# Another static order for the local attention stage, with its search pipelined over four row tiles

### What does this kernel compute?

```python
def _sparse_global_attention(x, qkv_w, scale):
    q, k, v = jnp.split(x @ qkv_w, 3, axis=-1)
    scores = jnp.einsum('bsh,bth->bst', q, k) * scale
    k_sparse = max(1, int(seq_len * SPARSITY_RATIO))      # 102 of 1,024
    topk_vals, _ = jax.lax.top_k(scores, k_sparse)
    kth = topk_vals[..., -1:]
    probs = jax.nn.softmax(jnp.where(scores >= kth, scores, NEG_INF), axis=-1)
    return probs @ v

scale = HEAD_DIM ** (-0.5)
local_out  = _full_attention(x, local_qkv_w, scale)       # the same without the top_k
sparse_out = _sparse_global_attention(x, sparse_qkv_w, scale)
mem_out    = _memory_head(x, ...)
pred_out   = _prediction_head(x, ...)
attn = jnp.concatenate([local_out, sparse_out, mem_out, pred_out], axis=-1) @ warboss_w + warboss_b
x = x + ga * attn                                         # then a second norm and a routed FFN
```

### Which lines change?

The loops of the local stage on all four engines become fixed lists of steps, one list per iteration, written out for every iteration without a loop register. A step appears in iteration `i` for tile `i - 1`, `i - 2` or `i - 3`. Semaphores are split by batch, the guess is stored positive (ScalarE's `Sign` gets `scale=-1.0`), the last count has a semaphore and buffers of its own, and the negated maxima are made in one operation at the end.

```diff
+            def count(t, r):                                        # ScalarE
                 act.wait_ge(q["k_up"], t * 4 + (r + 2))
-                act.activation(ajunk, s_all[:, t, :], ACT.Sign, bias=col(kneg, t * 4 + r),
-                               accum_out=col(kcount, t) if r == 3 else ksum[:]).then_inc(q["k_cnt"], 1)
+                if r == 3 and t < NT:
+                    act.wait_ge(q["s_lo"], 1)
+                    if t >= 2:
+                        act.wait_ge(q["k_c3"], t - 1)
+                act.activation(under[:, t % 2, :] if r == 3 and t < NT else ajunk, s_all[:, t, :], ACT.Sign,
+                               scale=-1.0, bias=col(kguess, t * 4 + r),
+                               accum_out=col(kcount, t) if r == 3 else ksum[:]).then_inc(q["k_c3" if r == 3 else "k_cnt"], 1)
...
-            with act.Fori(1, NT) as i:
-                act.wait_ge(q["b_sn"], i * 2 - 1)
-                spread(i - 1)
-                local_exp(i, 0)
-                count(i - 1, 0)
-                turned_local(i - 1, 1)
-                local_sum_out(i - 1, 0)
-                count(i - 1, 1)
-                local_exp(i, 1)
-                count(i - 1, 2)
-                turned_local(i, 0)
-                local_sum_out(i - 1, 1)
-                count(i - 1, 3)
...
+            for i in range(0, NT + 3):        # each step under "if 0 <= i - d < NT", left out here
+                    local_sum_out(i - 3, 1)
+                    count(i - 3, 3)
+                if i == 0:
+                    memory_exp()
+                    local_exp(i - 1, 0)
+                    spread(i - 1)
+                    count(i - 1, 0)
+                    turned_local(i - 2, 1)
+                    local_exp(i - 1, 1)
+                    count(i - 1, 1)
+                    local_sum_out(i - 2, 0)
+                    turned_local(i - 1, 0)
+                    count(i - 1, 2)
...
             def keep(t):                                            # VectorE
                 dve.wait_ge(q["k_up"], t * 4 + 5)
-                dve.tensor_scalar(kguess[:], col(kneg, t * 4 + 3), -1.0, None, ALU.mult).then_inc(q["k_th"], 1)
-                dve.wait_ge(q["k_th"], t + 1)
-                dve.scalar_tensor_tensor(kwork, s_all[:, t, :], kguess[:, 0:1], s_all[:, t, :], ALU.is_lt,
+                dve.scalar_tensor_tensor(kwork, s_all[:, t, :], col(kguess, t * 4 + 3), s_all[:, t, :], ALU.is_lt,
                                          ALU.mult).then_inc(q["k_y"], 1)
...
             def local_scores(i, b):
-                n = i * 2 + (b + 1)
-                dve.wait_ge(q["b_sl"], n)
-                dve.wait_ge(q["b_el"], n)
+                dve.wait_ge(q[f"b_sl{b}"], i + 1)
+                if i > 0:
+                    dve.wait_ge(q[f"b_el{b}"], i)
...
+            for i in range(0, NT + 3):
+                    inverse_local(i - 3, 1)
+                    local_scores(i - 1, 0)
+                if i == 0:
+                    memory_shift()
+                    eight(i - 3, 1)
+                    move(i - 2, 2)
+                    sparse_scores(i - 1, 0)
+                if i == 1:
+                    memory_weights()
+                    local_out(i - 3, 1)
+                    threshold(i - 3)
+                    keep(i - 2)
+                    guess(i - 1)
+                    local_scores(i - 1, 1)
+                    local_out(i - 3, 0)
+                    move(i - 1, 0)
+                    sparse_scores(i - 1, 1)
+                if i - 1 == NT - 1:
+                    negated_maxima()
+                    inverse_local(i - 1, 0)
+                    eight(i - 2, 0)
+                    move(i - 1, 1)
+                    strike(i - 2)
...
             def local_scores(i, b):                                 # TensorE
-                pe.wait_ge(q["b_qs"], n + 2)
-                pe.wait_ge(q["b_el"], n + 1)
+                pe.wait_ge(q[f"b_qs{b}"], i + 1)
+                if b == 1:
+                    pe.wait_ge(q["b_el0"], i + 1)
+                elif i > 0:
+                    pe.wait_ge(q["b_el1"], i)
...
+            for i in range(1, NT + 3):
+                    local_product(i - 3, 0)
+                    local_product(i - 3, 1)
+                    local_scores(i - 1, 0)
+                    local_mixed(i - 3, 1)
+                    sparse_scores(i - 1, 0)
+                    local_turn(i - 2, 1)
+                    local_mixed(i - 3, 0)
+                    local_scores(i - 1, 1)
+                    sparse_scores(i - 1, 1)
+                    local_turn(i - 1, 0)
```

More of the change, by code:

```diff
@@ L136, in build @@
         et = sb("et", [P, 2, NT, P])
-        rl = sb("rl", [P, 2])
+        rl = sb("rl", [P, TT])
         rs = sb("rs", [P, TT])
@@ L151, in build @@
         kmove = sb("kmove", [P, 1])
-        kneg = sb("kneg", [P, 4 * TT])
-        kguess = sb("kguess", [P, 1])
+        kguess = sb("kguess", [P, 4 * TT])
+        silu = sb("silu", [P, 3, GRP])
+        under = silu[:, 0:2, :].rearrange("p a c -> p (a c)").bitcast(BF16).rearrange("p (a c) -> p a c", a=2)
+        sjunk = early[:, 16 * P:18 * P].bitcast(BF16)
         kcount = sb("kcount", [P, TT])
@@ L188, in build @@
         w2 = sb("w2", [P, E, FC, P])
-        silu = sb("silu", [P, 3, GRP])
         w13s = silu[:, 0:2, :]
@@ L216, in build @@
         a_xh a_tr a_hs a_pa a_qk a_gl a_pb a_ev mem_s mem_e mem_d
-        qs0 b_qs b_sl b_sc b_nm b_se b_sn b_el b_tr b_ev b_pv b_o4 b_pr b_rl b_no
-        k_abs k_cnt k_up k_u k_th k_y k_m1 k_r k_m2 thr_r k_good k_sum k_flag k_slow0 k_slow1
+        qs0 b_qs0 b_qs1 b_sl0 b_sl1 b_sc0 b_sc1 b_nm0 b_nm1 b_se0 b_se1 b_el0 b_el1 b_tr0 b_tr1 b_ev0 b_ev1 b_pv0 b_pv1 b_o40 b_o41 b_pr0 b_pr1 b_rl0 b_rl1 b_no0 b_no1 b_sn
+        k_abs k_cnt k_c3 k_up k_u k_y k_m1 k_r k_m2 thr_r k_good k_sum k_flag k_slow0 k_slow1
         t_e t_p t_tr t_ev t_pv t_rs t_o4 t_xm t_x1 t_st mt_tr mt_ev mt_pr mt_ad
@@ L326, in _ @@
                 pool.dma_start(dst, src).then_inc(q["l_pool"], 16)
-            pool.sem_inc(q["b_qs"], 2)
             pool.memset(routed_m[:, NT:NT + 1, :], 0.0).then_inc(q["cst"], 1)
@@ L337, in _ @@
                       allow_small_or_imprecise_dtypes=True).then_inc(q["cst"], 1)
-            pool.iota(krank[:], pattern=[[-2, 16]], base=2 * (KTOP - 1) - S, channel_multiplier=0,
+            pool.iota(krank[:], pattern=[[2, 16]], base=S - 2 * (KTOP - 1), channel_multiplier=0,
                       allow_small_or_imprecise_dtypes=True).then_inc(q["cst"], 1)
@@ L367, in _, with padded_queries @@
             pool.wait_ge(q["a_qk"], NT + 2)
[L368 to L374, removed]
+            padded, kept = [0] * B, [0]
+            def padded_queries(i, b):
+                pool.wait_ge(q["k_y"], kept[0])
+                padded[b] += 1
+                if i > 0:
+                    pool.wait_ge(q[f"b_sl{b}"], i)
+                    pool.wait_ge(q[f"b_sc{b}"], i)
+                for head in range(2):
+                    last = pool.tensor_copy(qs[HD * (2 + head):HD * (3 + head), b, head, :],
+                                            qk[HD * head:HD * (head + 1), i + NT * b, :])
+                last.then_inc(q[f"b_qs{b}"], 1)
+            for i in range(1, NT + 1):
+                if 0 <= i - 1 < NT:
+                    padded_queries(i - 1, 0)
+                if 0 <= i - 1 < NT:
+                    padded_queries(i - 1, 1)
             def take_rows(b, j):
@@ L411, in _ @@
                 act.dma_start(dst, src).then_inc(q["l_small"], 16)
-            for name in ("a_hs", "b_el", "b_ev", "t_e", "t_ev", "k_cnt"):
-                act.sem_inc(q[name], 1 if name in ("b_ev", "k_cnt") else 2)
+            for name in ("a_hs", "t_e", "t_ev"):
+                act.sem_inc(q[name], 2)
             for name in ("a_qk", "a_gl"):
@@ L457, in local_exp @@
             def local_exp(i, b):
-                n = i * 2 + (b + 1)
-                act.wait_ge(q["b_nm"], n + 2)
-                act.wait_ge(q["b_tr"], n)
+                act.wait_ge(q[f"b_nm{b}"], i + 1)
+                if i > 0:
+                    act.wait_ge(q[f"b_tr{b}"], i)
                 act.activation(el[:, b, :].rearrange("p (a c) -> p a c", a=2), pb[0][:, :, :], ACT.Exp, scale=SCALE,
-                               bias=nml[:, b:b + 1], accum_out=col(lsum, i + NT * b)).then_inc(q["b_el"], 1)
+                               bias=nml[:, b:b + 1], accum_out=col(lsum, i + NT * b)).then_inc(q[f"b_el{b}"], 1)
@@ L464, in turned_local @@
             def turned_local(i, b):
[L465 to L468, removed]
+                act.wait_ge(q[f"b_tr{b}"], i + 1)
+                if i > 0:
+                    act.wait_ge(q[f"b_pv{b}"], i)
+                act.copy(et[:, b, :, :].rearrange("p (a c) q -> p a (c q)", a=2), pb[2][:, :, :]).then_inc(q[f"b_ev{b}"], 1)
@@ L470, in local_sum_out @@
             def local_sum_out(i, b):
-                n = i * 2 + (b + 1)
-                act.wait_ge(q["b_pv"], n + 2)
```

(207 more changed lines are left out.)

### Where does the old version spend its time?

One profiled execution on the slowest core, in us unless ns is written; L12 is line 12 of the kernel. 1 busy time (PEld: TensorE's weight loads), 2 busy tenths in 40 slices (PEclk: granted clock), 3 DMA queues, 4 the chain that ended last, 5 costly groups with the idle time before them and its releaser, 6 DMA issues.

```text
span 513.5 us, 7872 instructions
## 1 busy us (share of the span) xinstructions
PE 394.1 (77%) x2266; PEld 254.9 (50%) x2270; DVE 310.9 (61%) x883; ACT 273.4 (53%) x492; POOL 114.9 (22%) x156
## 2 busy tenths in 40 slices
PE   0859899679687419768688989994976869999980
PEld 0637445344343307645446555553854555666660
DVE  3454487787877684758666766775466742343223
ACT  2125367756656734853457888874575214555530
POOL 5420101000000000000344554323000034666430
PEclk9999999898989855969987999999695988999995
DMA  9960000000000000010000111100001041122104
GB/s 180 331 187 0 2 0 1 0 0 0 0 0 1 0 0 2 0 43 1 22 26 25 33 37 36 28 17 21 1 0 41 1 102 32 43 61 63 32 26 128
DMA packets 21857, 19.55 MB, mean 38 GB/s; under 512 B 6124, under 2 KB 17124, under 8 KB 21828
## 3 DMA queue, kind: packets, MB, share of 16 engines
q1 hardware_dynamic: 17472, 12.41, 8.6%
q0 software_dynamic: 3216, 6.21, 5.0%
q10 hardware_dynamic: 1140, 0.57, 0.5%
HBM read 14.06 MB, written 5.11 MB: 37 GB/s over the span
## 4 chain that ended last, share of the span: by engine, by line
PE 35%; DVE 24%; issue 15%; ACT 11%; DVEq 2%; DMA 1%; ACTq 0%; POOL 0%; SPq 0%; POOLq 0%
PE pb L1145 27%; ACT early L484 5%; PE pb L1239 4%; DVE early L801 3%; PE pb L1416 2%; DVE early L789 2%; DVE el L1073 2%; DVE early L840 2%; DVE k L796 2%; DVE s_all L848 1%; DVE kmove L779 1%; ACT el L515 1%; DVE el L1043 1%; ACT silu L593 1%; DVE kneg L781 1%
## 5 line engine op out<-in xcount | busy, mean ns | idle before, releaser
L1145 PE MATMUL pb<-w,et 128*128 x184 | 93.2, 631 | 1.2 <-ACT et L585 1.2
L381 POOL DMA_INDIRECT et<-rows_scratch,rows_from x46 | 45.9, 998 | 203.7 <-DVE rows_to L1028 154.3
L484 ACT ACTIVATE early<-s_all,kneg 128x1024 bf16<-128x1024 f32 (+1 forms) x64 | 73.7, 1151 | 16.9 <-DVE kneg L781 16.6
L1145 PE MATMUL pb<-qk,qs 128*128 128x512 f32 x128 | 66.3, 647 | 17.9 <-ACT el L461 16.7
L1073 DVE TENSOR_TENSOR el<-silu,pb 128x512 f32<-128x512 f32 x46 | 31.4, 682 | 70.0 <-ACT silu L593 70.0
L1145 PEld LDWEIGHTS pb<-w,el 128*128 128x128 f32 x368 | 47.3, 195 | 41.5 <-issue 41.5
L1145 PE MATMUL pb<-w,el 128*128 x368 | 51.8, 285 | 13.8 <-ACT el L598 8.3
L388 POOL DMA_INDIRECT y_scratch<-et,rows_to x46 | 45.2, 982 | 54.2 <-DVE et L1081 48.1
L1239 PE MATMUL pb<-ident,el 128*128 128x128 f32 x256 | 39.9, 307 | 10.6 <-DVE el L905 10.3
L1145 PEld LDWEIGHTS pb<-w,et 128*128 128x128 f32 x184 | 32.8, 199 | 28.2 <-issue 26.9
L593 ACT ACTIVATE silu<-pb 128x512 f32<-128x512 f32 x46 | 27.4, 596 | 34.9 <-PE pb L1145 34.5
(11 more groups left out here) (233 smaller groups left out, 644.9 us busy)
## 6 DMA issues: line engine op xcount, KB each, us to landing
w<-in_L_ffn_w_e_dram SPq DMA_DIRECT2D x2, 2048.0 KB, 11.3
x_sb<-y_scratch SPq DMA_DIRECT2D x16, 128.0 KB, 2.5
x_sb<-in_L_attn_x_dram SPq DMA_DIRECT2D x2, 512.0 KB, 6.2
rows_scratch<-x_sb SPq DMA_DIRECT2D x4, 256.0 KB, 2.7
out_dram<-x SPq DMA_DIRECT2D x8, 128.0 KB, 1.9
et<-rows_scratch,rows_from POOLq DMA_INDIRECT x46, 2.9
y_scratch<-et,rows_to POOLq DMA_INDIRECT x46, 2.3
silu<-in_L_ffn_w_s_dram SPq DMA_DIRECT2D x2, 256.0 KB, 4.9
```

The lines of the kernel that those rows point to most:

```text
L381: pool.indirect_dma_start(out=rows_in[:, n % 4, :], out_offset=None, in_=rows_d[b], in_offset=bass.IndirectOffsetOnAxis(ap=rows_from[:, b, ...
L484: act.activation(ajunk, s_all[:, t, :], ACT.Sign, bias=col(kneg, t * 4 + r), accum_out=col(kcount, t) if r == 3 else ksum[:]).then_inc(q[" ...
L1145: return pe.matmul(out, lhsT, rhs, start=start, stop=stop)
```

### What were the times without the change?

| | |
|---|---|
| time, median of 3 | 511.46 us (510.93 to 515.92) |
| the profiled execution's own time | 515.24 us |
| its span | 513.5 us |
| busy TensorE / VectorE / ScalarE / GpSimd | 394.1 / 310.9 / 273.4 / 114.9 us |
| mean granted TensorE clock | 0.899 |

### What happened to the run time?

The kernel now needs 6.0% less time.

The changed kernel takes 481.85 us (median of 4, 481.1 to 484.51) against 513.69 us for the kernel before on the same chip: a ratio of 0.940, 95% interval 0.937 to 0.943. That is faster, and more than two and a half times the gain that was forecast. The profiled execution has a span of 479.4 us, 34.1 less than the one before (which was 1.6 us above the median of its kernel).

The account below looks back on a forecast made before the run. It took waiting between engines in the local stage as the loss, with VectorE and TensorE's 12.5 us a tile as floor. 511.5 - 4.0 (periods) - 8.6 (tail) + 1.0 (start) gave 499.9; predicted 500 us, between 491 and 507.

Parts of the forecast that it names:

- The direction: Whole kernel: faster by over 1% with chance 0.80, within 1% 0.13, slower by over 1% 0.07.
- About 13.9 us a tile: Local stage, new order: predicted period per tile, with TensorE held for ScalarE's copy and a count waiting for the guess.
- The ring: Local stage before: score products wait 10.9 us for the previous tile's exponential, the exponential 22.5 us for VectorE's maximum.
- Seven periods: Local stage, first to last tile's second maximum: 97.3 us at 13.9 each instead of 101.3, saving 4.0.
- The sum: Local stage: 101.3 us between first and last tile's second maximum, set against seven times 13.9, or 97.3.
- The work stays nearly the same: Local stage: only three one-column operations per tile go; what moves is the order.
- The floor of 12.5 us: Local stage: lowest possible time per tile, taken from the busy time of VectorE and TensorE.
- a second limit: Local stage: TensorE, busy 12.5 us a tile, was counted with VectorE as setting the lowest time per tile.
- The tail: Last tile's maximum to last selected threshold: 24.6 us falls to 16, nine full passes plus some 5 us, saving 8.6.
- The cost at the start: Start of the local stage: the memory head's shift now stands ahead of the first maximum, costing about 1 us.
- The rival: Local stage: the count stalls ScalarE on the guess each tile, period 17 us, about 522 us; slower by over 1% 0.07.

### Why was the prediction wrong?

The main cause of the outcome is VectorE. Its stream of instructions already set the pace of the local stage before, though it showed as busy for only 80% of a tile, and the change took two kinds of gaps out of it: loop work ahead of its instructions, and waits for the counts that ScalarE makes for the search. The period, from one tile's maximum to the next tile's, went from 15.57 to 12.03 us, and the tail, from the last tile's maximum to the end of the selection, from 24.6 to 14.4.

With the loops alone written out the kernel took 502.15 us instead of 513.4; with the new steps and semaphores as well 500.19; with the new order as well 481.85. Of the last 18.3 us, 8.3 come back when the search is put one iteration later; the other 10 are the order within a tile. With that order VectorE's wait for counts falls from 1.5 to 0.4 us a tile, against the same steps in the old order, and the period from 13.72 to 12.04. That VectorE sets the new period is shown by one more full pass on it per tile: its busy time grew by 0.95 us a tile, the period by 0.69. The direction came out as forecast, and the shorter tail with it; the loops and VectorE's own gaps were not in the forecast.

- **"About 13.9 us a tile" failed.** It came from one walk through the new order, which added waits of TensorE and ScalarE to the period. Both waits exist (TensorE stands 0.8 us a tile for the copy of the turned probabilities, ScalarE 1.0 for the guess), but on engines that are not the limit: the period of 12.03 is VectorE's 11.32 us of busy time and its 0.71 us of gaps. The ring that was held to be the loss before, score products that wait 10.9 us and exponentials that wait 22.5 (both over four tiles), is likewise waiting of these two engines. Seven periods were to save 4.0 us and saved 20.3. The sum was off by itself, too: it set seven steady periods against 101.3 us, of which the first two took only 9.85 and 13.49. With the loops alone written out the period was 13.91, and the same seven took 92.4 us, 8.9 less.
- **"The work stays nearly the same" failed too.** Only three small operations were counted, and the loop was not. Around VectorE's loop branch (L881) the kernel before shows this in its chain of waits (start us, us, what; DVEq is VectorE's sequencer, and L839 to L850 are the register steps and waits ahead of the next instructions):

```profile
112.00 0.06 DVE x L762
112.06 0.03 issue
112.09 0.06 DVEq L881
112.15 0.24 issue
112.39 0.06 DVEq L881
112.45 0.06 issue
112.51 0.02 DVEq L839
112.53 0.07 issue
112.60 0.18 DVE early L840
112.78 0.07 issue
112.86 0.04 DVEq L847
...
113.17 0.04 DVEq L850
113.21 0.54 issue
```

  The maximum (L840) starts 0.60 us after the update of `x` (L762), with the loop written out 0.27. The steps from 112.86 on run under that maximum, which lasts until 113.83, and cost nothing: the next pass follows 1.28 us after its start, written out 1.26. Writing out VectorE's loop alone brought the period from 15.57 to 14.25, all four loops 13.91. The Trainium skill, Advanced Engine Details and Errata, Control Flow Timing, gives about 51 ns for a branch and 108 ns for a compare-and-branch; by that, VectorE's six turns would have been worth about 1 us (6 x 0.16, an estimate from that page). The trace shows more: the loop's turn takes 0.36 us from 112.09 to 112.45, and writing out VectorE's loop was worth 9.1 us (513.37 less 504.25), most of which is thus not the branch.
- **The floor of 12.5 us was not a floor.** It was VectorE's busy time in the old form, and the form itself makes it longer: 12.5 a tile with loops, 12.1 written out (36.43 / 3), 11.7 without the small steps (34.95 / 3), 11.3 in the new order, where neighbours overlap more.
- **TensorE was not a second limit.** Its 12.5 us a tile were partly a lower clock, granted 0.95 of full speed from 104.20 to 166.50 before and 1.00 after; the score products fell from 689 to 599 ns. With VectorE's loop alone written out, at 1.00, TensorE was busy for 11.4 us a tile (45.77 / 4). But the clock did not set the period: before, the four tiles from 104.20 on took 15.59, 15.57, 15.57 and 15.57 us at granted clocks of 0.90, 0.99, 0.89 and 1.00, and in that run, at 1.00 throughout, the period was still 14.25.
- **The tail held as a mechanism.** Nine passes remain, as counted; 16 us were forecast and 14.4 measured, 10.2 saved instead of 8.6. With the search one iteration later the tail is 22.5 us, so it is the start in the own iteration that shortens it. The cost at the start was 0.2 us, not 1.
- **The rival did not come.** ScalarE's wait for the guess, which was to make the period 17 us, is there with 1.0 us, but the exponential behind it does not wait, and the score products find their banks free. It costs at most the 0.4 us a tile that VectorE waits for the second count: from 110.41, behind the guess, to the end of that count at 114.78 ScalarE runs without a gap. No run tested this.

The Trainium skill, Perfetto Trace Analysis, Optimization Strategy, says to look for the gaps of the engine that limits a stretch and for what ends them. The trace agrees: VectorE had 3.1 us a tile of gaps before (15.57 less 12.47 busy) and 0.71 after, and the difference is two thirds of the period's fall. The rest is the shorter busy time, 12.47 to 11.32. Four tiles before, and VectorE's waits for counts in them:

```profile
104.20:166.50 62.30, 49.75 (x278) 25.41 (x277) 49.88 (x134) 39.22 (x72) 4.03 (x14) 0.95 0.00 0
```

```profile
DVE kmove L779 <- ACT early L484: 4.1, 4, 1.0
```

What stays open in part is why the same loops cost 1.66 us a tile in the old order and 0.39 in the new, where the four middle iterations were looped. One piece is shown. In the old order the loop's turn stands behind the short update of `x`, and costs 0.33 us there together with the register steps behind it (0.60 less 0.27). In the new order it stands behind a full pass (L854 from 103.56 with the loop, L828 from 139.30 without), and the next instruction follows that pass's start after 1.13 us with the loop and 1.12 without. For the rest a reading is that register steps run under the long pass in front of them unless a wait holds the queue, and the new order has fewer such waits (no reciprocal right ahead of its user, a third of the wait for counts); no run took these apart. Nor did a run separate the removed steps from the split semaphores, which together were worth 2 us.

### What carries over to other kernels?

When no engine is full, take the gaps of the fullest one row by row, and ask of each whether it is a wait for another engine or sequencer work of its own; here order removed the first, constants in place of loop registers the second. A wait on an engine with slack is not simply added to the period; walk a new order for several turns, until the distances between the engines stop changing. Busy time in a trace need not be a floor: here it fell by 1.1 us a tile with nearly the same work. And a sum over periods should keep the shorter first ones apart from the steady ones.

### What did the runs show of the hardware?

- Register work for a loop cost VectorE 1.32 us per tile of some 34 instructions when only its loop was written out, and the same loops cost 0.39 us on all engines in another order.
- The turn of VectorE's loop, with the register steps behind it, cost 0.33 us behind a short instruction (0.35 us long) and nothing that can be measured behind a pass of 1.21 us (1.13 us to the next instruction against 1.12).
- A pass of VectorE with a duration of 1.22 us added 0.95 us of busy time when it was put between two others, and 0.69 us to the period.
